# A four-layer graph and mixture-of-experts kernel: hidden state turned back straight from its tile, expert logits computed in token order, weight splitting moved to the next stage, final places carried in dispatched rows, 71 blocks

## The diff under test

Six parts.

1. The stage behind the LSTMs transposes from `Y` itself, four banks deep and unrolled; the copy through `hT` on ScalarE goes.
2. The router of the last layer takes the turned tokens as the stationary operand, so that logits come out with tokens on the partitions; one matmul of 512 columns, a copy of `lT` and four small transposes per group become four matmuls with 8 columns.
3. Of the nine experts' weights the router stage splits only the shared one, on ScalarE and VectorE behind its loop. The other eight are loaded and split in 16 halves on ScalarE and VectorE inside the shared stage; GpSimd splits none.
4. In the shared stage each group has two row tiles: the second is a copy by ScalarE with its own place number. The routed stage reads the place from the row: five small VectorE operations per block become one copy, and GpSimd copies the four numbers for its scatters. GpSimd issues three scatters, not one, before it waits for those of the block before.
5. 71 blocks instead of 72.
6. In the router stage of the second layer, TensorE and VectorE run one group further ahead of ScalarE. The fill of the row table uses two tiles.

```diff
-BLOCKS = 2 * TOKENS // BLOCK + E1
+BLOCKS = (2 * TOKENS + E1 * (BLOCK - 1)) // BLOCK
...
 # router stage of the second layer, TensorE (VectorE: group(4) -> group(5))
-                    if t.has(3):
-                        turn(pe, *t.group(3), xn, psT, xn_ready, xnT_ready, t_done)
-                    if t.has(1):
-                        g, v = t.group(1)
+                    if t.has(4):
+                        turn(pe, *t.group(4), xn, psT, xn_ready, xnT_ready, t_done)
+                    if t.has(2):
+                        g, v = t.group(2)
...
 # start of the graph stage, VectorE
+                dve.wait_ge(fill_ready, 2)
+                nc.vector.tensor_scalar(fill[:, 1, :, D].bitcast(I32), ids_sb[:, B + NQ:B + 2 * NQ], float(BLOCK), None,
+                                        ALU.add).then_inc(fill_ready, 1)
...
 # stage behind the LSTMs
-                        nc.scalar.copy(hT[:, u, :], Y[:, cols(g)]).then_inc(h_ready.sem, 1)
...
-                        turn(pe, it * 2 + u, u, hT, psT, h_ready, x_ready, t_done)
+                for g in range(G):
+                    if g >= 4:
+                        pe.wait_ge(x_ready.sem, x_ready.done(g - 4))
+                    for b in range(NB):
+                        at = (g * NB + b) * P
+                        last = nc.tensor.transpose(psT[g % 4][:, b * P:(b + 1) * P], Y[:, at:at + P], ident)
+                    last.then_inc(t_done, 1)
...
 # router stage of the last layer
-            @block.gpsimd
-            def _(pool):
-                for e in range(E1 + 1):
...
-                    nc.gpsimd.tensor_copy(part[:, :, 0, :], full).then_inc(high_ready, 1)
-                    pool.wait_ge(high_ready, e + 1)
-                    nc.gpsimd.tensor_tensor(part[:, :, 1, :], full, part[:, :, 0, :].bitcast(F32), ALU.subtract)\
-                        .then_inc(low_ready, 1)
...
+                dve.wait_ge(high_ready, 1)
+                nc.vector.tensor_tensor(shared[:, :, 1, :], shared_raw, shared[:, :, 0, :].bitcast(F32), ALU.subtract)
...
-                        nc.tensor.matmul(psR[v][0:E1, :], cst("wr"), xnT[:, v, :], start=True, stop=True)\
-                            .then_inc(r_done.sem, 1)
...
-                            last = nc.tensor.transpose(psL[v][:, b * E1:(b + 1) * E1], lT[0:E1, v, b * P:(b + 1) * P],
-                                                       ident[0:E1, 0:E1])
+                            last = nc.tensor.matmul(psL[v][:, b * E1:(b + 1) * E1], xnT[:, v, b * P:(b + 1) * P],
+                                                    cst("wr"), start=True, stop=True)
...
 # shared stage
+                with sp.Fori(0, 2 * E1) as h:
+                    sp.wait_ge(wlow_ready.sem, wlow_ready.done(h - 1))
+                    sp.dma_start(raw, ffn1[:, 0:E1 * EW].rearrange("p (h c) -> p h c", c=FK * D)[:, bass.ds(h, 1), :])\
+                        .then_inc(raw_loaded, 16)
...
-                        pool.wait_ge(xa_ready.sem, xa_ready.done(g))
-
+                        pool.wait_ge(ids_ready.sem, ids_ready.done(g))
+                        pool.sem_inc(groups_taken, 1)
+                        pool.wait_ge(xb_ready.sem, xb_ready.done(g))
                         pool.sem_inc(groups_taken, 1)
                         send(v, 0)
...
+                def split_low(h):
+                    dve.wait_ge(whigh_ready.sem, whigh_ready.done(h))
+                    nc.vector.tensor_tensor(halves[:, bass.ds(h, 1), 1, :], raw,
+                                            halves[:, bass.ds(h, 1), 0, :].bitcast(F32), ALU.subtract)\
+                        .then_inc(wlow_ready.sem, 1)
...
+                    nc.vector.tensor_copy(xa[v][0][:, :, D].bitcast(I32), ids_of)
+                    nc.vector.tensor_scalar(xa[v][1][:, :, D].bitcast(I32), ids_of, 1.0, None, ALU.add)\
+                        .then_inc(ids_ready.sem, 1)
...
+                def second_rows(g, v):
+                    act.wait_ge(xa_ready.sem, xa_ready.done(g))
+                    act.wait_ge(rows_sent.sem, rows_sent.done(g - 2))
+                    nc.scalar.copy(xa[v][1][:, :, 0:D], xa[v][0][:, :, 0:D]).then_inc(xb_ready.sem, 1)
...
+                def split_high(h):
+                    act.wait_ge(raw_loaded, h * 16 + 16)
+                    nc.scalar.copy(halves[:, bass.ds(h, 1), 0, :], raw).then_inc(whigh_ready.sem, 1)
...
 # routed stage, GpSimd
+                    pool.wait_ge(ids_kept.sem, ids_kept.done(n))
+                    pool.sem_inc(blocks_taken, 1)
+                    nc.gpsimd.tensor_copy(id_out[u], row_ids[:, bass.ds(n, 1), :]).then_inc(ids_out, 1)
+                    pool.wait_ge(ids_out, n + 1)
+                    pool.sem_inc(blocks_taken, 1)
                     pool.wait_ge(row_ready.sem, row_ready.done(n))
-                    pool.wait_ge(ids_out.sem, ids_out.done(n))
                     pool.sem_inc(blocks_taken, 1)
-                    send(u, 0)
+                    for j in range(NQ - 1):
+                        send(u, j)
                     if at != 0:
                         arrived(q if u else q - 1, 1 - u)
-                    for j in range(1, NQ):
-                        send(u, j)
+                    send(u, NQ - 1)
```

More of the change, by code:

```diff
@@ L53 @@
 SMALL = [("ident", 128), ("iota", 256), ("pidx", 1), ("eidx", EC), ("ones", 128),
-         ("below", P), ("blk", BLOCKS), ("blkrow", BLOCKS), ("pos", NQ), ("rank0", E0), ("rank1", E1),
+         ("below", P), ("blk", BLOCKS), ("rank0", E0), ("rank1", E1),
          ("wq", D), ("wv", D), ("wout", D), ("ahead", HEADS), ("adj", P), ("adjT", P),
@@ L851, in body @@
                 def body(t):
-                    if t.has(4):
-                        g, v = t.group(4)
+                    if t.has(5):
+                        g, v = t.group(5)
                         dve.wait_ge(t_done.sem, t_done.done(g - 2))
@@ L861, in body @@
                                                 bias, ALU.add).then_inc(l_used.sem, 1)
-                over_groups(dve, body, ahead=4, behind=1)
+                over_groups(dve, body, ahead=5, behind=1)
             @block.scalar
@@ L880, in body @@
                             .then_inc(rh_ready.sem, 1)
-                over_groups(act, body, ahead=4, behind=1)
+                over_groups(act, body, ahead=5, behind=1)
             @block.tensor
@@ L897, in body @@
                             .then_inc(r_done.sem, 1)
-                    if t.has(-1):
-                        g, v = t.group(-1)
+                    if t.has(0):
+                        g, v = t.group(0)
                         pe.wait_ge(rh_ready.sem, rh_ready.done(g))
@@ L905, in body @@
                         last.then_inc(l_done.sem, 1)
-                over_groups(pe, body, ahead=4, behind=1)
+                over_groups(pe, body, ahead=5, behind=1)
         route("0", logits0, prob0, tq0, tw0, mask0, small_t, cst("rank0"), E0, True)
@@ L1235, in build @@
         v2 = take(2, W)
-        fill = take(NQ, ROW)
+        fill = take(2, NQ, ROW)
         with nc.Block() as block:
@@ L1262, in _ @@
                 sp.dma_start(w_raw, raw_weights(1)).then_inc(s_lstm, 16)
[L1263 to L1266, removed]
+                sp.wait_ge(fill_ready, 3)
+                block_rows = rows_dram.rearrange("(n q p) c -> p n q c", p=P, q=NQ)
+                with sp.Fori(0, BLOCKS // 2) as j:
+                    for u in range(2):
+                        sp.dma_start(block_rows[:, bass.ds(j * 2 + u, 1)], fill[:, u:u + 1]).then_inc(s_fill, 16)
+                if BLOCKS % 2:
+                    sp.dma_start(block_rows[:, BLOCKS - 1:BLOCKS], fill[:, 0:1]).then_inc(s_fill, 16)
                 sp.wait_ge(s_fill, 16 * BLOCKS)
@@ L1647, in build @@
         take = carve()
-        hT = take(2, W)
         with nc.Block() as block:
[L1650 to L1661, removed]
-                        nc.scalar.copy(hT[:, u, :], Y[:, cols(g)]).then_inc(h_ready.sem, 1)
+            t_done = sem("h_t_done")
+            x_ready = steps("h_x_ready", 4)
+            psT = banks[0:4]
             @block.tensor
             def _(pe):
-                t_done.open(pe)
-                with pe.Fori(0, G // 2) as it:
-                    for u in range(2):
-                        turn(pe, it * 2 + u, u, hT, psT, h_ready, x_ready, t_done)
+                for g in range(G):
[5 more added lines that the diff above has]
+                    last.then_inc(t_done, 1)
             @block.vector
@@ L1673, in _ @@
                 x_ready.open(dve)
[L1675 to L1686, removed]
+                for g in range(G):
+                    dve.wait_ge(t_done, g + 1)
+                    nc.vector.tensor_tensor(X[:, g * W:(g + 1) * W], X[:, g * W:(g + 1) * W], psT[g % 4][:, :], ALU.add)\
+                        .then_inc(x_ready.sem, 1)
+                    if g > 0:
+                        dve.wait_ge(x_ready.sem, x_ready.done(g - 1))
+                        group_stats(g - 1)
```

(103 more changed lines are left out.)

32 lines of the change are left out of this document (7 added, 25 removed).

## The program it belongs to

```python
x = x + _L0_gnn_ref(_layernorm(x), ...)        # attention over 256 edges
x = x + _L0_ffn_ref(_layernorm(x), ...)        # 6 experts, top 2, router of two layers
x = x + _L1_gnn_ref(_layernorm(x), adj, ...)   # two graph products, then windowed LSTMs
x = x + _L1_ffn_ref(_layernorm(x), ...)

def _L1_ffn_ref(x, Wr, W1s, b1s, W2s, b2s, W1p, b1p, W2p, b2p):   # E = 8, K = 2, F = 512
    shared = gelu(x @ W1s + b1s) @ W2s + b2s
    rw = jax.nn.softmax(x @ Wr, axis=-1)
    topw, topi = jax.lax.top_k(rw, K)
    topw = topw / jnp.sum(topw, axis=-1, keepdims=True)
    mask = jnp.sum(jax.nn.one_hot(topi, E) * topw[..., None], axis=-2)
    h = gelu(jnp.einsum('bsd,edf->bsef', x, W1p) + b1p)
    priv = jnp.einsum('bsef,efd->bsed', h, W2p) + b2p
    return shared + jnp.einsum('bsed,bse->bsd', priv, mask)
```

## Baseline

| what | before |
|---|---|
| median of the runs | 2723.55 us |
| profiled execution: own time, span | 2725.19 us, 2723.1 us |
| busy PE / DVE / ACT / POOL | 83% / 79% / 63% / 34% |
| stage that turns `Y` back: statistics of the first and the last group start | 1609.7, 1652.2 us |
| router stage of the last layer: first normalise starts, last store of logits ends | 1659.7, 1745.5 us |
| shared stage: first and last scatter issue | 1801.1, about 2139 us |
| routed stage: scatters | 288, for 72 blocks |

### Its profile

How to read it: one execution, slowest core, us unless ns; L and a number is a source line. 1 busy time by engine, 2 the same in 40 slices (tenths; PEclk the granted TensorE clock), 3 DMA queues, 4 the chain that set the end, 5 groups by cost and what they waited for, 6 DMA issues and landing times. The chain is left out here.

```text
span 2723.1 us, 48920 instructions
## 1 busy us (share of the span) xinstructions
PE 2264.5 (83%) x11724; PEld 1830.0 (67%) x11724; DVE 2138.2 (79%) x4622; ACT 1706.0 (63%) x2947; POOL 912.7 (34%) x798
## 2 busy tenths in 40 slices
PE   3997988499999898789999985647777899999970
PEld 2995965377777698577898862225555677777750
DVE  7665964588888887888888889766676699999968
ACT  1552334488888744888888862413433588888865
POOL 0000000377777500000000004047777465666650
PEclk9997999799999999999999976868888899999985
DMA  3000000244445393000000002001111122222219
GB/s 144 0 0 1 0 19 0 83 121 121 121 119 121 95 214 96 0 8 0 1 1 1 0 0 70 0 28 50 51 52 50 47 83 80 78 79 81 83 58 370
DMA packets 139127, 172.05 MB, mean 63 GB/s; under 512 B 16364, under 2 KB 93432, under 8 KB 137912
## 3 DMA queue, kind: packets, MB, share of 16 engines
q1 hardware_dynamic: 117048, 126.70, 16.9%
q0 software_dynamic: 17408, 36.21, 3.9%
q10 hardware_dynamic: 4608, 8.39, 0.8%
HBM read 105.63 MB, written 65.60 MB: 63 GB/s over the span
## 5 line engine op out<-in xcount | busy, mean ns | idle before, releaser
L253 PE MATMUL bank<-t 128*128 128x512 f32 (+1 forms) x2232 | 906.2, 406 | 80.4 <-POOL t L1152 20.8
L255 PE MATMUL bank<-t 128*128 128x512 f32 (+1 forms) x2232 | 865.8, 388 | 0.0
L254 PE MATMUL bank<-t 128*128 128x512 f32 (+1 forms) x2232 | 864.9, 387 | 0.0
L253 PEld LDWEIGHTS bank<-t 128*128 128x128 f32 x2232 | 431.0, 193 | 200.1 <-issue 54.3
L255 PEld LDWEIGHTS bank<-t 128*128 128x128 f32 x2232 | 428.8, 192 | 83.9
L254 PEld LDWEIGHTS bank<-t 128*128 128x128 f32 x2232 | 431.6, 193 | 65.8
L2169 POOL DMA_INDIRECT outs_scratch<-t x288 | 292.8, 1017 | 214.1 <-DMA outs_scratch<-t 109.7
L1564 ACT ACTIVATE t<-bank,t 128x512 f32<-128x512 f32 (+1 forms) x504 | 292.8, 639 | 60.6 <-PE bank L255 39.1
L1934 POOL DMA_INDIRECT rows_scratch<-t x256 | 260.7, 1018 | 186.7 <-DVE t L1971 105.7
L1158 POOL TENSOR_TENSOR t<-t 128x512 fp32r<-128x512 f32 x192 | 261.8, 1370 | 112.6 <-ACT t L1112 112.6
L1152 POOL TENSOR_TENSOR t<-t 128x512 fp32r<-128x512 f32 x32 | 56.4, 1763 | 509.6 <-ACT t L1122 509.6
(11 more groups left out here) (258 smaller groups left out, 3938.9 us busy)
## 6 DMA issues: line engine op xcount, KB each, us to landing
t<-mask_scratch SPq DMA_DIRECT2D x192, 256.0 KB, 3.3
rows_scratch<-t SPq DMA_DIRECT2D x72, 264.0 KB, 5.1
t<-rows_scratch SPq DMA_DIRECT2D x72, 264.0 KB, 2.9
t<-outs_scratch SPq DMA_DIRECT2D x32, 512.0 KB, 10.2
X<-xT_dram SPq DMA_DIRECT2D x8, 1024.0 KB, 14.3
out_dram<-X ACTq DMA_DIRECT2D x32, 256.0 KB, 8.0
t<-ffn_dram SPq DMA_DIRECT2D x9, 512.0 KB, 3.5
outs_scratch<-t POOLq DMA_INDIRECT x288, 2.2
```

The costliest lines, as they stand in the source:

```text
L253: nc.tensor.matmul(dst, w_low, x_high, start=start, stop=False)
L254: nc.tensor.matmul(dst, w_high, x_low, start=False, stop=False)
L255: return nc.tensor.matmul(dst, w_high, x_high, start=False, stop=stop)
```

## A guess before measuring

VectorE's pace was put just under the router's 1.6 us a group; TensorE bounds the routed stage, GpSimd's scatters the shared one. 29 + 7 + 1 - 2 - 3 - 1 = 31 us saved: 2692 us, range 2678 to 2706.

## Timing with the edit

Change in run time: -0.34%.

The kernel takes 2715.06 us (median of 13 runs, 2712.33 to 2717.29) against 2723.55 us for the kernel before (median of 13 runs, 2719.55 to 2730.39); the ratio is 0.9966, 95% interval [0.9958, 0.9974]. The gain is real but 8.5 us, where 31 were forecast.

The account below looks back on a forecast made before the run.

Parts of the forecast that it names:

- VectorE's contention with GpSimd goes: Last layer's router stage: without GpSimd's splitting, four normalising operations of VectorE take 1.11 us throughout, in place of 6.07.
- Thirty-two groups at 1.6 us: Last layer's router stage: transposes at most 0.66 us and eight passes 1.05 us, overlapped 1.6 us a group.
- The 51 us of the forecast: Last layer's router stage: time of its thirty-two groups, before 4 for the start and 2 for the shared expert's split.
- 29 us saved: Last layer's router stage: 57 us in place of 85.8, the largest term of the forecast.
- One block less saves 7: Routed stage, bound by TensorE: 32 matmuls a block, 6.65 us a block, one block fewer, 7 us saved.
- The VectorE operations that went there: Routed stage: the id operations leaving VectorE were hidden, so no saving was counted for them.
- The shared stage stays at GpSimd's pace, with 3 more for waits and contention: Shared stage: 256 scatters set the pace, copies and splits fit idle time; second wait per group and contention cost 3 us.
- 2.0 between the row numbers and the first scatter: Shared stage: a later start, from memsets and ScalarE's copy, costs 2 us.
- The stage behind the LSTMs: Stage behind the LSTMs: held by VectorE, gains 1 us.
- The second layer's router stayed: Second layer's router: TensorE is already full there, so its time stays the same.
- The 1 us for the graph stage's start: Graph stage: its start costs 1 us.

Follow-up runs that it names:

- the kernel with the dense head: Kernel after plus 16 float32 matmuls of 512 columns before the last layer's router loop, results not read; 2728.80 us, ratio 0.9953.

## Afterwards

### Why the prediction missed the size of the gain

The main cause of the measured outcome: in the router stage of the last layer TensorE now runs at a granted clock of 0.50, its 1.2 GHz level, for the whole stage, and is the engine that sets the pace at 2.45 us a group. With only the old form of the logits (one product of 512 columns, a copy, four small transposes per group) put back into the kernel after, the clock is 1.00 from the first groups on, the pace 1.96 us, and the kernel takes 0.9918 of the time before where the change as a whole takes 0.9966: the new form costs about 13 us by the ratios (16 by the medians) of what the other parts gain. In the traces that stage took 93.1 us from the last statistics to the last store in the kernel before, 88.2 in the kernel after and 74.5 with the old form put back. With the new form alone put into the kernel before it took 106.6.

Point by point:

- "VectorE's contention with GpSimd goes": right. Before, four normalising operations took 6.07 us beside GpSimd's weight splitting and 1.11 us without it; now they take 1.11 us throughout. With the splitting gone and the old form of the logits the stage is 74.5 us from the last statistics to the last store, against 93.1. The Trainium skill, GPSIMD Engine Reference, section 8 (Key points), says that GpSimd shares its SBUF interfaces with VectorE and that they contend when VectorE's instruction is in a 2-port performance mode or has two SBUF inputs. The slowdown beside GpSimd is in the trace, with these numbers; in which mode the normalising operations ran no row shows.
- "Thirty-two groups at 1.6 us" in the router stage: the step that failed. I took 1.05 us for eight passes from the second layer's router, whose rows were recorded at a clock of 1.00, and the transposes too, and never asked whether the new mix of work would be granted that clock. At 1.00 the price was right and even high: with 16 long matmuls at the head of the stage the unchanged groups behind them ran at 1.28 to 1.55 us, with 0.97 us for eight weight loads. But the clock then fell to 0.50 within the stage and the same group took 2.46 us. The 51 us of the forecast were 77 to 79 (32 times 2.40 to 2.45). Of 29 us saved 4.9 arrived, and 3.7 with the split of the shared expert's weights behind the loop, which the 29 had counted.
- The Trainium skill, TensorE: Matmul & The Clock Gate, Part 1 (What's actually happening), says that a monitor sets the clock by how busy the array has been. The rows show the two levels that the Trainium skill gives there, 0.50 and 1.00 of full speed. But TensorE was recorded as busy 16.00 of 16.00 us at 0.50: the busy share of the profile alone does not tell the clock, which has to be read in its own column.
- "One block less saves 7": right; from the last scatter of the shared stage to the last of the routed stage it is 7.1 us less. The VectorE operations that went there changed nothing, as forecast: 188.9 us busy in 200 became 173.6, and TensorE stayed at 199.5.
- "The shared stage stays at GpSimd's pace, with 3 more for waits and contention": its pace stayed, 76 scatters in 100 us in both, and from the first to the last scatter 340.6 us became 339.4. The copies and splits fitted into idle time of ScalarE and VectorE. Whether the 3 us came cannot be told: in the six kernels that differ from the kernel after only in the router stage this stretch took 333.2 to 349.1 us.
- The start of that stage came 4.5 us later relative to the logits: 1.2 for the shared expert's split behind the router's loop, 2.0 between the row numbers and the first scatter, as forecast, and 1.3 not explained.
- The stage behind the LSTMs gained 1.8 us, 1 forecast. The second layer's router stayed, as forecast: 92.9 us in both, from the load of ScalarE's table ahead of it to the first reduction behind it. The 1 us for the graph stage's start cannot be told from the scatter of the runs; the last LSTM mark moved by 0.6 us.

That eight weight loads of 128 columns, each for 8 streamed columns, might take 1.83 us at either clock was refuted: with one float32 product of 512 columns added per group, its result not read, the clock rose to 1.00, eight loads took 0.97 us instead of 1.83, and the group fell from 2.45 to 2.33 us though it did more. The whole stage did not gain by it: 90.6 us against 88.2, as the clock rose only some 16 us after the first transposes. Which property of an instruction mix the clock follows was not settled: up to three spare bf16 matmuls of 512 columns, on constants (an identity matrix and small integers), did not raise it, and one float32 product on real data did. Width, type and data differ between the two, and no run changed one of them alone.

### What to carry to other kernels

A duration of TensorE holds for the clock at which it was recorded: before a sum is made for a changed stage, read the granted clock of the rows it uses, and price the stage at 0.50 too if its long products are replaced by many short ones. Fewer streamed columns are less time only at an equal clock. At 1.00 a group with four products of 8 columns took 1.28 to 1.55 us, against 1.96 with one 512-column product, its copy and four small transposes. At the 0.50 that it was granted it took 2.45 and lost by 0.5 us a group. Moving work away from a contended pair of engines paid 18.6 us in this stage (93.1 to 74.5 with the old form of the logits), so such parts of a joined change should be kept and the others tried one by one.

### What the runs showed of the hardware that was not expected

- TensorE can be without a pause and stay at 0.50: 100% of 60 us (1670 to 1730 us) in the kernel after, also with 1536 spare bf16 columns per group (three spare matmuls, 3.65 us a group).
- The clock can fall without any idle time: from 1.00 to 0.50 at about 1685.6 us in the kernel with the dense head, with TensorE busy 2.00 of 2.00 us from 1684 to 1686 us and again from 1686 to 1688 us.
- A group can take less time with more work in it: 2.33 us with one float32 product of 512 columns added, at a clock of 1.00, against 2.45 without it at 0.50. The stage as a whole took 2.4 us more, for the groups before the clock rose.
- Weight loads follow the clock as products do: four took 0.72 us and then 0.42, eight took 1.83 and 0.97.
